# Laying out the value blocks of an attention layer by DMA instead of by matmul

### What is the reference?

```python
Q = (src @ Wq.T + bq).reshape(B, T, H, hd)
K = (src @ Wk.T + bk).reshape(B, T, H, hd)
V = (src @ Wv.T + bv).reshape(B, T, H, hd)
logits = jnp.einsum('bqhd,bkhd->bhqk', Q, K) * scale
logits = gamma * _zscore_last(logits, T)
probs = jax.nn.softmax(logits, axis=-1)
attn = jnp.einsum('bhqk,bkhd->bqhd', probs, V).reshape(B, T, D)
attn = attn @ Wo.T + bo
x = _layernorm(src + attn, ln1_g, ln1_b)
```

### What does the change do?

z_sync is new and runs on SyncE between the work of the first layer and the experts of the second. It stores the class tokens' value rows to memory once. For each pair it then issues four DMAs that lay the values of one image, heads of one parity, on one half of the partitions of z_vblk, and two that read the class token's row back, repeated on 64 partitions. The zeros that the mask made are written once for each of the three buffers. The stage "vrep" is gone from TensorE, VectorE and ScalarE with its waits. GpSimd's product for the class token's query waits for the class scores of the pair two before, where it waited for the scores.

```diff
-                   ("vrep", 2), ("x2T", 6), ("pv", 4), ("oproj", 5), ("mask", 2), ("logits", 6), ("scale", 3),
+                   ("x2T", 6), ("pv", 4), ("oproj", 5), ("mask", 2), ("logits", 6), ("scale", 3),
...
+        def vblk_loaded(u):
+
+            i = (u - 1) % 3
+            return x_loaded[i], 16 * ((PAIRS + 2 - i) // 3) + 64 * ((u - 1) // 3 + 1)
+
+        def vb_loaded(u):
+
+            return prev_loaded[u % 2], 32 * (PAIRS // 2 + (u + 1) // 2)
+
+        def z_sync(sp):
+
+            sp.wait_ge(set_up, 4)
+            sp.wait_ge(z_v_taken, 1)
+            sp.dma_start(cls_v_dram, z_cls_v).then_inc(z_cls_v_stored, 16)
+            sp.wait_ge(z_cls_v_stored, 16)
+            for u in range(1, TILES):
+                sp.wait_ge(z_v_taken, u + 1)
+                wait(sp, z_pv_done, u - 3)
+                for s in range(2):
+                    for a in range(2):
+                        values = V_ALL[S * s:S * s + S, u - 1].rearrange("p (b e) -> p b e", b=BLOCKS)
+                        sp.dma_start(z_vblk[u % 3][S * a:S * a + S, s, :, HD * a:HD * (a + 1)], values[:, :, HD * a:HD * (a + 1)])\
+                            .then_inc(x_loaded[(u - 1) % 3], 16)
+                wait(sp, z_own_ready, u - 2)
+                for s in range(2):
+                    b = 2 * (u - 1) + s
+                    sp.dma_start(vb[u % 2][S * s:S * s + S], cls_v_dram[b:b + 1].broadcast_to([S, D])).then_inc(prev_loaded[u % 2], 16)
...
-                wait(pe, z_vb_ready, before_z("vrep", "qkv", u))
...
-            def replicate(u):
-
-                pe.wait_ge(z_v_taken, u + 1)
-                wait(pe, z_vblk_ready, u - 1)
-                wait(pe, z_pT_ready_v, before_z("pT", "vrep", u))
-                wait(pe, z_var2, before_z("oproj", "vrep", u))
-                wait(pe, z_vb_ready, u - 1)
-                pe.wait_ge(z_k_taken, u + 1)
-                pe.wait_ge(z_q_taken, u + 1)
-                tw = K("twice").rearrange("p (s m) -> p s m", s=2)
-                for s in range(2):
-                    pe.matmul(PS[:, 2, s * D:(s + 1) * D], tw[:, s], V_ALL[:, u - 1], start=True, stop=True)
-                    b = 2 * (u - 1) + s
-                    mm = pe.matmul(PS[S * s:S * s + S, 1, 0:D],
-                                   ident[0:IMAGES, b:b + 1].broadcast_to([IMAGES, S]), z_cls_v, start=True, stop=True)
-                mm.then_inc(z_vrep_done, 1)
...
-                pe.wait_ge(z_vblk_ready, u)
+                pe.wait_ge(*vblk_loaded(u))
...
-                elif stage == "vrep" and u > 0:
-                    act.wait_ge(z_vrep_done, u)
-                    wait(act, z_own_ready, u - 2)
-                    copy(vb[i], PS[:, 1, 0:D]).then_inc(z_vb_ready, 1)
...
+                    v.memset(z_vblk[i][S * a:S * a + S, :, :, HD * (1 - a):HD * (2 - a)], 0.0)
...
-                elif stage == "vrep":
-                    v.wait_ge(z_vrep_done, u)
-                    wait(v, z_pv_done, u - 3)
-                    v.tensor_tensor(z_vblk[u % 3][:, :, :, 0:2 * HD],
-                                    PS[:, 2, 0:2 * D].rearrange("p (s b e) -> p s b e", s=2, b=BLOCKS),
-                                    K("half_cols").rearrange("p (b e) -> p b e", b=BLOCKS).unsqueeze(1)
-                                    .broadcast_to([P, 2, BLOCKS, 2 * HD]), ALU.mult)\
-                        .then_inc(z_vblk_ready, 1)
...
-                    wait(g, z_s_done, u - 2)
+                    wait(g, z_cls_done, u - 2)
...
-                    g.wait_ge(z_vb_ready, u)
+                    g.wait_ge(*vb_loaded(u))
...
             q_sync(sp)
+            z_sync(sp)
```

More of the change, by code:

```diff
@@ L262, in build @@
         ZERO = sb("zero", [P, D])
+        cls_v_dram = nc.dram_tensor("class_values", [IMAGES, D], F32, kind="Internal").ap()
         xg_dram = nc.dram_tensor("tokens_by_expert", [max(NT0, NT1) * P, D], F32, kind="Internal").ap()
@@ L1345, in build @@
         (z_var, z_rstd, z_src, z_xT_done, z_xT_ready, z_v_done, z_k_done, z_q_done, z_v_taken, z_q_taken, z_k_taken,
-         z_centred, z_masked, z_qcls_ready, z_vrep_done, z_vblk_ready, z_vb_ready, z_s_done, z_sq_ready,
+         z_centred, z_masked, z_qcls_ready, z_cls_v_stored, z_s_done, z_sq_ready,
          z_w_ready, z_squares, z_deviation, z_r_ready, z_zs_ready, z_ex_ready, z_pT_done, z_pT_ready_a, z_pT_ready_v,
@@ L1349, in build @@
          z_x2_ready, z_x2T_done, z_x2T_ready) = sems(
-            "z_", "var rstd src xT_done xT_ready v_done k_done q_done v_taken q_taken k_taken centred masked qcls_ready vrep_done "
-                  "vblk_ready vb_ready s_done sq_ready w_ready squares deviation r_ready zs_ready ex_ready pT_done pT_ready_a "
+            "z_", "var rstd src xT_done xT_ready v_done k_done q_done v_taken q_taken k_taken centred masked qcls_ready cls_v_stored "
+                  "s_done sq_ready w_ready squares deviation r_ready zs_ready ex_ready pT_done pT_ready_a "
                   "pT_ready_v own_ready pv_done o_ready oT_done oT_ready op_done var2 rstd2 x2n "
@@ L1356, in build @@
                    ("scored", 3), ("centre", 2), ("pT", 4), ("own", 4), ("cls", 3), ("kept", 2), ("root", 3),
-                   ("vrep", 2), ("x2T", 6), ("pv", 4), ("oproj", 5), ("mask", 2), ("logits", 6), ("scale", 3),
+                   ("x2T", 6), ("pv", 4), ("oproj", 5), ("mask", 2), ("logits", 6), ("scale", 3),
                    ("xT", 1), ("scores", 2)]
         ALL = TILES
-        PAIRS_ONLY = ("norm", "stats", "qkv", "centre", "own", "xT", "mask", "vrep", "cls")
+        PAIRS_ONLY = ("norm", "stats", "qkv", "centre", "own", "xT", "mask", "cls")
         NZ = {s: TILES + (s not in PAIRS_ONLY) for s, _ in ORDER_Z}
@@ L1461, in p_t @@
                 wait(pe, z_pT_ready_v, u - 1)
-                wait(pe, z_vblk_ready, before_z("vrep", "pT", u))
                 wait(pe, z_var2, before_z("oproj", "pT", u))
@@ L1500, in out_projection @@
                 wait(pe, z_var2, m - 1)
-                wait(pe, z_vblk_ready, before_z("vrep", "oproj", m))
                 wait(pe, z_pT_ready_v, min(PAIRS, before_z("pT", "oproj", m)))
@@ L1562, in z_tensor @@
             pe.wait_ge(h_quant, TILES)
-            step = {"xT": to_features, "qkv": qkv, "vrep": replicate, "cls": class_scores, "scores": scores, "pT": p_t,
+            step = {"xT": to_features, "qkv": qkv, "cls": class_scores, "scores": scores, "pT": p_t,
                     "pv": pv,
```

### What did one profiled run look like?

How to read it: one execution, slowest core, us unless ns; L and a number is a source line. 1 busy time by engine, 2 the same in 40 slices (tenths; PEclk the granted TensorE clock), 3 DMA queues, 4 the chain that set the end, 5 groups by cost and what they waited for, 6 DMA issues and landing times.

```text
span 1127.3 us, 19704 instructions
## 1 busy us (share of the span) xinstructions
PE 849.8 (75%) x6019; PEld 701.4 (62%) x6020; DVE 484.6 (43%) x1548; ACT 302.9 (27%) x833; POOL 440.4 (39%) x700
## 2 busy tenths in 40 slices
PE   5887886079999598986998998897204999999500
PEld 4666664058888477765686777776203888888400
DVE  3665664211111479864566556663400111111155
ACT  1222221022332145532433333331001223322100
POOL 0443342433221445421444445452274332232475
PEclk9998997579999679786657668855555999999855
DMA  6325500335552512000000000000032555555023
GB/s 194 106 78 169 189 17 13 108 105 151 152 158 78 155 32 62 29 2 1 1 1 1 1 1 2 1 1 1 23 125 82 153 157 150 154 158 149 19 81 84
DMA packets 49779, 88.64 MB, mean 79 GB/s; under 512 B 10030, under 2 KB 33254, under 8 KB 49576
## 3 DMA queue, kind: packets, MB, share of 16 engines
q1 hardware_dynamic: 34696, 61.21, 18.2%
q0 software_dynamic: 12480, 23.37, 7.0%
q10 hardware_dynamic: 2528, 3.12, 1.0%
HBM read 66.35 MB, written 18.19 MB: 75 GB/s over the span
## 4 chain that ended last, share of the span: by engine, by line
PE 64%; DVE 11%; POOL 10%; issue 7%; ACT 2%; DMA 2%; ACTq 2%; SPq 0%; POOLq 0%; DVEq 0%
PE banks L869 11%; PE banks L856 10%; PE banks L861 7%; POOL tokens_by_expert L764 4%; PE banks L1395 4%; PE banks L360 3%; POOL scratch L1939 3%; PE banks L371 3%; PE banks L1479 3%; PE banks L1020 2%; PE banks L1422 2%; ACTq L501 2%; PE banks L1424 2%; PE banks L1505 2%; PE banks L1466 1%
## 5 line engine op out<-in xcount | busy, mean ns | idle before, releaser
L883 ACT ACTIVATE scratch<-banks,scratch 128x128 f32<-128x128 f32 x360 | 99.6, 376 | 280.5 <-PE banks L861 280.5
L869 PE MATMUL banks<-w_sb,scratch 128*128 x720 | 132.5, 334 | 0.0
L856 PE MATMUL banks<-scratch,w_slots 128*128 128x128 f32 x720 | 126.5, 300 | 0.0
L833 POOL DMA_DIRECT2D results_by_expert<-scratch x60 | 32.6, 544 | 240.0 <-DVE scratch L904 240.0
L869 PEld LDWEIGHTS banks<-w_sb,scratch 128*128 128x128 f32 x720 | 115.4, 190 | 7.0
L904 DVE TENSOR_TENSOR scratch<-banks,rows_sb 128x192 f32<-128x192 f32 x60 | 21.5, 358 | 227.7 <-PE banks L869 227.7
L856 PEld LDWEIGHTS banks<-scratch,w_slots 128*128 128x128 f32 x720 | 97.9, 197 | 15.2 <-issue 1.1
L861 PE MATMUL banks<-scratch,w_slots 64*128 64x128 f32 x720 | 90.8, 329 | 0.0
L476 ACT ACTIVATE scratch<-banks 96x256 f32<-96x256 f32 (+3 forms) x117 | 42.1, 372 | 140.5 <-PE banks L366 71.2
L845 PE MATMUL banks<-consts_sb,scratch 128*128 128x128 f32 x60 | 17.5, 292 | 81.7 <-DMA scratch<-tokens_by_expert 81.6
L1575 ACT ACTIVATE scratch<-banks 96x256 f32<-96x256 f32 (+6 forms) x105 | 41.2, 397 | 135.8 <-PE banks L1381 47.2
(11 more groups left out here) (263 smaller groups left out, 1700.7 us busy)
## 6 DMA issues: line engine op xcount, KB each, us to landing
w_slots<-in_w SPq DMA_DIRECT2D x60, 288.0 KB, 3.0
w_slots<-in_w SPq DMA_DIRECT2D x180, 96.0 KB, 2.8
w_sb<-in_w SPq DMA_DIRECT2D x12, 576.0 KB, 4.2
scratch<-in_x_feat SPq DMA_DIRECT2D x16, 384.0 KB, 3.1
scratch<-tokens_by_expert POOLq DMA_DIRECT2D x60, 96.0 KB, 2.2
results_by_expert<-scratch POOLq DMA_DIRECT2D x60, 96.0 KB, 1.9
tokens_by_expert<-zero SPq DMA_DIRECT2D x4, 864.0 KB, 4.5
scratch<-scratch ACTq DMA_DIRECT2D x16, 168.0 KB, 2.4
```

Of the source, the lines that this page charges most:

```text
L856: pe.matmul(PS[:, 2 + 2 * k2 + half, k * P:(k + 1) * P], w1[:, n * P:(n + 1) * P], xt[:, 0], start=True, stop=False)
L869: mm = pe.matmul(PS[:, 6 + k2, 0:D], HIDT[k2][:, k], W2[:, bass.ds(e, 1), k].rearrange("p a d -> p (a d)"), start=k == 0, stop=k == FFK - 1)
L883: last = act.activation(HIDT[k2][:, n], PS[:, 2 + 2 * k2 + n // PAIRS_FF, n % PAIRS_FF * P:(n % PAIRS_FF + 1) * P], func, bias=bias[k2][:, ...
```

### How long did it take before?

| what | value |
|---|---|
| median of 3 runs | 1131.37 us |
| lowest, highest | 1123.46, 1131.66 us |
| the profiled execution | 1129.14 us, its span 1127.3 us |
| TensorE matmul busy | 849.8 us, 75% |
| VectorE busy | 484.6 us, 43% |
| ScalarE busy | 302.9 us, 27% |
| GpSimd busy | 440.4 us, 39% |
| mean granted TensorE clock | 0.795 of full speed |

### What did the forecast say?

The prediction took TensorE to bound the second-layer attention. It counted a gain of 28 us, two thirds of the 42.5 us of removed matmuls, less 1 us for extra constants and the first store: 1104 us, range 1087 to 1122.

### What happened to the run time?

New time over old: 0.9613, so faster.

The changed kernel took 1085.01 us (median of 4 runs, 1083.86 to 1087.72), the kernel before, with one more run beside it, 1130.62 us. The ratio is 0.9613, with a 95% interval of 0.9569 to 0.9657: 3.9% faster, 45.6 us between the medians. The profiled execution of the changed kernel took 1087.72 us, its span is 1085.5 us.

The account below looks back on a forecast made before the run.

Parts of the forecast that it names:

- What bounds the stage: Second-layer attention: TensorE bounds it, busy 224.46 of 255 us, with the matmuls of L1422 and L1424 on the path.
- The time removed: Second-layer attention: all 64 matmuls of L1422 and L1424 go, 2.66 us a pair, 42.5 us over 16 pairs.
- How much of it comes back: Second-layer attention: of the 42.5 us of removed matmuls, two thirds, 28 us, would come back.
- those chains: Second-layer attention: ScalarE's feature copies and VectorE's 11.89 us of work in 16 us, brought forward by shorter pairs.
- The DMAs hidden: SyncE's six DMAs a pair: landing hidden, 1,536 packets taking 9.1 us, under the pair time of some 15 us.
- The forecast's way to a slower kernel: SyncE's DMA queue: 64-byte runs cost twice the mean packet, 18 us a pair, giving 1179 us; chance of slower 0.08.
- The extra constants: Start of the kernel: extra constants, with the first store, cost 1 us.
- The clock: Granted clock: assumed to keep alternating about its mean of 0.65.

### Why was the prediction right about the direction and the cause, and wrong about the size?

**What bounds the stage: right.** The forecast said that TensorE bounds the attention of the second layer and that the four matmuls which lay out the values and the class token's row for each pair are on the path. The main cause of the gain is the TensorE time of these matmuls. With them and TensorE's waits for their banks put back beside the DMAs, their results read by nobody, the kernel took 1126.63 us; with only these waits put back it took 1086.99 us (ratios to the kernel before 0.9977 and 0.9628, intervals clear of each other). The 39.6 us between the two are the larger part of the 45.6 us by which the change made the kernel faster (1130.62 to 1085.01 us).

**The time removed: right.** The forecast took 2.66 us a pair from 12 pairs and got 42.5 us. The whole stage shows 22.65 + 21.19 = 43.84 us for the two kinds of matmul.

**How much of it comes back: this step failed.** The forecast held back a third of the 42.5 us, counted 28 us and gave 1104 us, with 1087 as the lower end; 1085.01 us is below it. With the time counted in full its own sum gives 1131.37 - 42.5 + 1 = 1089.9 us. The reasons given were that TensorE already waited for ScalarE's feature copies and that VectorE was busy for 11.89 of 16 us in a stretch at high clock, so that shorter pairs would bring those chains forward. The third itself was not worked out from any row. The chains did not fill the time set free: in the stage TensorE's wait for those copies went from 12.5 to 13.3 us, its idle time as a whole from 31.70 to 29.37 us, and its busy time fell by 45.45 us.

Pieces of the chain that ended last show why, in one turn at high clock of each kernel (start, us, what), the kernel before first:

```profile
652.94 0.56 PE banks L1422 x2
...
655.30 1.32 PE banks L1479 x24
...
659.55 1.50 POOL scratch L1839
...
662.35 2.02 PE banks L1395 x8
```

```profile
631.82 1.39 PE banks L1489 x24
...
636.13 1.50 POOL scratch L1837
...
638.94 1.12 PE banks L1423 x8
```

and the last matmuls of each in the timeline, with TensorE's idle time ahead of them in brackets:

```profile
662.35 2.02 PE L1395 MATMUL banks<-scratch,w_small_sb 96*96 96x128 f32 x8 [1.97 <-ACT scratch L1575]
...
638.94 1.12 PE L1423 MATMUL banks<-scratch,w_small_sb 96*96 96x128 f32 x8 [1.97 <-ACT scratch L1584]
```

The wait for ScalarE's copy is the end of a chain that TensorE itself starts with its value products (L1479, then L1489) and that runs over VectorE and GpSimd. From the start of these products to the next feature matmuls (L1395, then L1423) it took 7.05 us before and 7.12 us after, and TensorE was idle for 1.97 us at its end in both. The removed matmuls, some 2.0 us here, stood ahead of its start, so without them the whole chain starts that much earlier. In turns at low clock the matmuls cost more: five of the 16 pairs had all theirs there, some 3.5 us a pair. A busy share of 74% of another engine was no reason for a discount while no row showed TensorE waiting longer for it.

**What the multiply, the copy and the waits were worth: not resolved, a few us.** The waits alone put back moved the kernel from 1085.01 to 1086.99 us, with ratios to the kernel before of 0.9613 and 0.9628 whose intervals overlap. The multiply on VectorE and the copy on ScalarE, put back beside the matmuls, took it from 1126.63 to 1131.61 us, ratios 0.9977 and 0.9995, again overlapping. Beside matmuls of 8 columns the same two took it from 1109.68 to 1115.53 us, ratios 0.9827 and 0.9859. Both pairs point the same way, but each compares two chips, so a share of about 5 us in the gain is likely and not shown. Medians of 2.0, 39.6 and 5.0 us sum to 46.6 us, beside 45.6 measured.

**The DMAs hidden: right, though their price was put more than six times too high.** The forecast expected the landing time to be hidden and gave 9.1 us a pair for 1,536 packets of 64 bytes, from 0.095 us for the mean packet of the kernel before. The stage's packets took 0.0124 us in the mean, so its 1,760 a pair over 16 engines take 1.4 us. With the whole old step beside the DMAs the kernel took 1131.61 us, ratio 0.9995 to the kernel before: the DMAs cost nothing measurable. The copies within SBUF landed in 2.1 us in the median, and no engine shows a wait for them. The Trainium skill, "DMA: Bandwidth & Descriptors", section "Why small descriptors are slow (HBM only)", says that transfers within SBUF do not suffer the penalty of small packets. No run here shows that: the stage's mean packet, of 112 bytes (3.15 MB in 28,160), took about twice as long for each byte as the mean packet of the kernel before. What the trace shows is that the cost was small and hidden. The forecast's way to a slower kernel, a queue that sets the pace at 18 us a pair, took its price from packets of 1.8 KB in the mean (61.21 MB in 34,696), which said nothing about packets of 64 bytes.

**The extra constants: right.** The forecast took off 1 us. From the first constant to the first statistics the kernel took 3.28 us before and 4.52 us after, 1.24 us more.

**The clock: right for this change, and not in general.** The forecast let the granted clock stand, and it went from 0.68 to 0.67 in the stage. With only the waits back it was 0.72 and with matmuls of 8 columns 0.59, so it does not stay put whatever is changed; the last section has the rows.

### What carries over to other kernels?

Where an engine is the bound and its groups stand back to back in the chain, price the removal of some at their full busy time in that stage. Before holding any of it back, look where the chain behind each wait starts: if it starts from work that stands behind the removed groups on the same engine, as here, it starts earlier without them. Layout work on TensorE (matmuls on constants that copy rows) can go to DMAs when the operand is used a turn or two later, even in runs of 64 bytes within SBUF; but price those packets from packets of their own size. To see what a step costs, put its instructions, its waits and its consumers back one at a time: the kernel with narrow matmuls, multiply and copy put back at once took 1115.53 us and seemed to blame the waits, yet the waits put back alone left it at 1086.99 us.

### What did the runs show of the hardware that was not expected?

**A matmul of 8 columns cost over half of one of 192.** With the four matmuls of each pair at 8 columns, read by nobody, the kernel took 1109.68 us, 22.7 us above the one with only their waits (1086.99 us); at 192 columns it took 1126.63 us, 39.6 us above. So 4% of the columns cost 57% of the time. The narrow ones show 13.23 + 9.45 = 22.68 us busy for their 128 records, where those of 192 columns show 22.68 + 21.09 = 43.77 us; their weight loads are hardly shorter, 10.83 + 6.52 against 11.61 + 7.02 us. To make such a matmul narrower is worth far less than to leave it out.

**TensorE with fewer gaps ran at a lower granted clock.** In the stage of that run with narrow matmuls TensorE was busy for 226.96 of 241.60 us and the clock was 0.59, a mix of the levels 1.2 and 2.4 GHz; with 192 columns it was busy for 223.60 of 256.55 us at 0.69. Three successive stretches of 14 us in the run with narrow matmuls (length, busy us of TensorE, its weight loads, VectorE, ScalarE and GpSimd, then TensorE's clock, DMA share, GB/s):

```profile
640.00:654.00 14.00, 13.86 (x109) 12.67 (x108) 9.17 (x26) 5.35 (x12) 7.55 (x12) 0.63 0.09 14
654.00:668.00 14.00, 13.86 (x109) 12.69 (x107) 9.17 (x26) 5.35 (x12) 7.31 (x11) 0.63 0.11 17
668.00:682.00 14.00, 13.86 (x109) 12.69 (x108) 9.16 (x26) 5.35 (x12) 7.30 (x11) 0.63 0.11 16
```

Every stretch looks like the one before, at 0.63. In the changed kernel two successive turns look like this:

```profile
623.00:635.00 12.00, 11.99 (x125) 10.76 (x124) 9.66 (x28) 5.66 (x13) 7.29 (x11) 0.69 0.11 18
635.00:646.30 11.30, 8.18 (x89) 7.45 (x75) 8.89 (x26) 4.96 (x12) 7.29 (x11) 0.90 0.12 18
```

One is full and partly at low clock, the next has 3 us of idle time at 0.90. Over the stage of the seven profiled kernels the clock rises with TensorE's idle time: 14.6 us of it at 0.59, 17.8 at 0.60, 29.4 at 0.67, 31.7 and 32.3 at 0.68, 33.0 at 0.69, 35.7 at 0.72.

In the run with narrow matmuls the other matmuls took 226.96 - 22.68 = 204.3 us, with 192 columns 223.60 - 43.77 = 179.8 us, and with the waits alone 177.5 us. Idle time was 14.6, 33.0 and 35.7 us. So against the waits alone the stage with narrow matmuls grew by 22.7 us for themselves and 26.8 us for the slower others, less 21.1 us of filled gaps: 28.3 us. Wide ones made it 43.3 us longer. That the medians of the whole kernel are 22.7 us apart, just the narrow matmuls' own busy time, is chance: most of the slower clock's cost was hidden in the gaps, not all of it.

The Trainium skill, "TensorE: Matmul & The Clock Gate", section "What's actually happening", says that activity releases the throttle. Two stretches of the kernel before, the first in this stage and the second in the experts of the second layer, columns as above:

```profile
570.00:585.00 15.00, 15.00 (x79) 11.72 (x83) 7.65 (x25) 4.50 (x12) 5.19 (x10) 0.50 0.01 1
900.00:950.00 50.00, 50.00 (x358) 43.04 (x357) 9.08 (x29) 15.10 (x55) 14.70 (x28) 1.00 0.54 157
```

TensorE was busy throughout both, at 1.2 GHz in the one and at 2.4 GHz in the other. The second fits the rule; the first does not, and here the measurement decides. So a busy share alone does not tell the clock. What the gate reacts to in this kernel stays open; no run here varied it alone.

**A better clock made up for the added waits, and no more.** The kernel with only the waits back was granted 0.72 in the stage, the changed kernel 0.67. TensorE's busy time was 177.52 and 183.81 us, its idle time 35.74 and 29.37 us, the length of the stage 213.26 and 213.18 us. Which of the two, clock or gaps, brought about the other is not shown.
